# The residual of the state-space stage added by an identity product on TensorE

### What is the reference?

```python
x = x + ssm(layernorm(x))                 # the stage that is touched
# ssm(hidden):
mu, var = mean(hidden), var(hidden)
hn = (hidden - mu) / sqrt(var + 1e-5) * ln_w + ln_b
x, gate = split(hn @ in_w.T + in_b)       # 512 channels each
x = silu(conv4(x))                        # causal, per channel
dt_raw, b, c = split(x @ xp_w.T)          # 64, 16, 16
dt = softplus(dt_raw @ dtp_w.T + dtp_b)
state_t = exp(dt_t * a) * state_{t-1} + (dt_t * x_t) * b_t   # 512 x 16 states
y_t = sum_n(state_t * c_t) + D * x_t
return hidden + (y * silu(gate)) @ out_w.T + out_b
```

### Which lines change?

The addition to X leaves VectorE. TensorE waits for base and adds it into the bank of the output projection with one product with the identity for each of the two tiles of 128 tokens; ScalarE copies the finished sum to X, in the same slot in which VectorE added, and signals `x_done` itself.

```diff
@@ ScalarE, tail
                         nc.scalar.activation(yT[:, m, :], ps_out[:, m % 2, :], ACT.Identity).then_inc(y_ready, 1)
+                if t == T_ADD:
+                    act.wait_ge(out_ready, i + 1)
+                    nc.scalar.activation(X[:, bass.ds(i * TT, TT), :], ps_out[:, :, :], ACT.Identity).then_inc(x_done, 1)
@@ VectorE, tail
-                if t == T_ADD:
-                    dve.wait_ge(out_ready, i + 1)
-                    dve.wait_ge(base_ready, i + 1)
-                    there = X[:, bass.ds(i * TT, TT), :]
-                    nc.vector.tensor_tensor(there, there, ps_out[:, :, :], ALU.add).then_inc(x_done, 1)
@@ TensorE, tail
                     pe.wait_ge(out_w_loaded, 16)
+                    pe.wait_ge(base_ready, i + 1)
                     for r in range(TT):
                         nc.tensor.matmul(ps_out[:, r, :], one0[R_OUT, 0:P], brow[R_OUT, 0:D], start=True, stop=False)
+                        base = X[:, bass.ds(i * TT + r, 1), :].rearrange("p a d -> p (a d)")
+                        nc.tensor.matmul(ps_out[:, r, :], ident[:, :], base, start=False, stop=False)
                         for m in range(MC):
                             mm = nc.tensor.matmul(ps_out[:, r, :], yT[:, m, r * P:(r + 1) * P], out_w[:, m, :],
                                                   start=False, stop=(m == MC - 1))
```

### Where does the old version spend its time?

How to read it: one execution, slowest core, us unless ns; L and a number is a source line. 1 busy time by engine, 2 the same in 40 slices (tenths; PEclk the granted TensorE clock), 3 DMA queues, 4 the chain that set the end, 5 groups by cost and what they waited for, 6 DMA issues and landing times. The chain is left out here.

```text
span 3436.9 us, 60308 instructions
## 1 busy us (share of the span) xinstructions
PE 2871.8 (84%) x21562; PEld 2064.8 (60%) x21563; DVE 2347.2 (68%) x5371; ACT 1673.8 (49%) x3170; POOL 1140.5 (33%) x772
## 2 busy tenths in 40 slices
PE   5888888888868997477589999999978978987997
PEld 3666565656546665244355555555446657876887
DVE  5999999999982543799756666666334536653565
ACT  3666666666642443345324545555334535642332
POOL 2888888888840000000000000000000102234665
PEclk9989999999977998788779999999678989968999
DMA  3212111111210001000110111111021330044553
GB/s 127 99 50 93 55 80 68 68 80 56 92 60 26 16 16 42 10 1 1 34 22 12 21 21 21 21 21 21 1 68 29 58 53 17 1 154 173 192 192 127
DMA packets 59717, 197.32 MB, mean 57 GB/s; under 512 B 12607, under 2 KB 36927, under 8 KB 49511
## 3 DMA queue, kind: packets, MB, share of 16 engines
q1 hardware_dynamic: 54215, 179.91, 16.5%
q0 software_dynamic: 5280, 14.44, 1.2%
HBM read 153.46 MB, written 15.36 MB: 49 GB/s over the span
## 5 line engine op out<-in xcount | busy, mean ns | idle before, releaser
L360 POOL TENSOR_TENSOR mamba_u<-mamba_dtx,mamba_bc 128x1024 f32<-128x1024 f32 x256 | 598.7, 2362 | 144.1 <-PE mamba_ps_y L623 144.0
L446 ACT ACTIVATE mamba_ps_decay<-mamba_dt,mamba_a 128x256 f32<-128x256 f32 x1024 | 426.3, 463 | 218.5 <-DVE mamba_hc L533 152.5
L524 DVE TENSOR_TENSOR_SCAN mamba_ps_decay<-mamba_ps_decay,mamba_u 128x1024 f32<-128x1024 f32 x192 | 439.4, 2288 | 11.1 <-POOL mamba_u L360 11.1
L1792 ACT ACTIVATE self_prob<-self_ps_t 128x1024 f32<-128x1024 f32 x256 | 255.5, 1023 | 216.1 <-DVE self_ps_t L1901 173.1
L2019 PE MATMUL self_ps_s<-self_qk 16*128 16x256 f32 x1968 | 301.4, 426 | 54.5 <-DVE self_top L1890 47.8
L2045 PE MATMUL self_ps_t<-self_qk 20*128 20x256 f32 x2048 | 315.2, 436 | 0.8 <-ACT self_prob L1792 0.8
L1890 DVE CUSTOM_DVE_ANT_0 self_sums<-self_ps_s,self_bias 128x256 f32<-128x256 f32 x492 | 179.3, 421 | 157.0 <-PE self_ps_s L2019 142.9
L1730 POOL TENSOR_TENSOR self_ao<-self_part 128x512 f32<-128x512 f32 x16 | 20.4, 1274 | 798.3 <-DVE self_part L1918 798.3
L2019 PEld LDWEIGHTS self_ps_s<-self_qk 16*128 16x128 f32 x1968 | 180.1, 197 | 151.7 <-DVE self_top L1890 94.0
L1223 ACT ACTIVATE cross_prob<-cross_ps_t 120x1024 f32<-120x1024 f32 x128 | 130.9, 1024 | 267.7 <-PE cross_ps_t L1475 267.7
L1315 DVE TENSOR_REDUCE cross_top<-cross_ps_s 128x8 f32<-128x960 f32 x128 | 148.2, 1158 | 159.3 <-PE cross_ps_s L1443 159.3
(11 more groups left out here) (423 smaller groups left out, 6459.3 us busy)
## 6 DMA issues: line engine op xcount, KB each, us to landing
mamba_bc<-mamba_rows SPq DMA_DIRECT2D x32, 2048.0 KB, 9.4
dealt<-in_moe_w_dram SPq DMA_DIRECT2D x39, 1024.0 KB
self_qk<-self_stage SPq DMA_DIRECT2D x128, 96.0 KB, 3.8
cross_q<-cross_q SPq DMA_DIRECT2D x32, 224.0 KB, 2.8
experts_got<-rows SPq DMA_DIRECT2D x39, 128.5 KB, 2.3
X<-in_x_dram SPq DMA_DIRECT2D x4, 1024.0 KB, 8.6
cross_q<-cross_topT SPq DMA_DIRECT2D x256, 2.0 KB
scratch<-X SPq DMA_DIRECT2D x16, 256.0 KB, 6.7
```

The lines of the kernel that those rows point to most:

```text
L360: nc.gpsimd.tensor_tensor(u[:, g % NU, :, :], dtx[k][:, m:m + 1, :].broadcast_to([P, Q, N]), bc[k][:, Q * q:Q * (q + 1), :], ALU.mult).the ...
L446: ins = nc.scalar.activation(decay_of(g)[:, s, :], dt[k][:, m, :], ACT.Exp, scale=a[:, m, Q * q + s:Q * q + s + 1])
L524: nc.vector.tensor_tensor_scan(flat(h_of(g)), flat(decay_of(g)[:, :, :]), flat(u[:, g % NU, :, :]), 0.0, ALU.mult, ALU.add).then_inc(h_rea ...
L1792: nc.scalar.activation(prob[n % RING][:, 2 - 2 * e:4 - 2 * e, :, :].rearrange("p j a n -> p j (a n)"), ps_t[1 - e][:, :, :], ACT.Exp).then ...
```

### How fast was the old version?

| What | Value |
|---|---|
| median of 3 runs | 3436.9 us (3432.48 to 3440.86) |
| the profiled execution, its own time | 3439.06 us |
| its span | 3436.9 us |
| busy over the span | PE 2871.8, DVE 2347.2, ACT 1673.8, POOL 1140.5 us |
| 400 to 600 us, of 200 us | PE 166.84, DVE 191.11, ACT 138.90, POOL 171.31 us; granted clock 0.93 |
| last addition to X of the stage starts | 1000.4 us |
| addition to X on VectorE | 16 x 676 ns |

### Did it help?

Slower: a run takes 0.92% more time than it did.

The changed kernel took 3463.5 us (median of 4 runs, 3446.0 to 3478.7) against 3434.7 us (median of 4, 3429.2 to 3440.9): ratio 1.0092, 95% interval 1.0053 to 1.0130, slower. The profiled execution is the fastest of the four.

A forecast was written before the change was run, and what follows sets the result against it. The prediction took the stage to be bound by a loop in which VectorE waits for GpSimd and GpSimd for TensorE; 15 batches times 1.0 us plus some 1 us gave +16 us, 3453 us; predicted 3452 us, range 3442 to 3459.

The forecast's parts named there:

- VectorE isn't the bound, and its 0.68 us are worth nothing: State-space stage: VectorE waits for GpSimd, GpSimd for TensorE; taking 0.68 us per batch off VectorE only lengthens its wait.
- The copy on ScalarE fits in: ScalarE has 1.88 us idle behind the copy's place, so a copy of about 0.6 us fits.
- The products cost 1.0 us per batch: TensorE ahead of slot 8's sum: two identity products at 0.50 us each, arriving whole at slot 15's scan.
- The batch grows by the products' time alone: Stage total: 15 batches times 1.0 us and some 1 us behind the last batch, +16 us.
- VectorE's work is the bound after all and its relief counts: Rival: slack at u 15 is given back, 16 x 0.68 us saved, 3426 us; faster by over 0.2% had chance 0.08.
- TensorE's wait for the last write to X (`x_done`), which now ends earlier, would absorb some of the delay: In-between case: TensorE's `x_done` wait, 0.7 us per batch, absorbs part of the delay; about 3443 us, no separate chance.

### Why it is slower, and why the prediction was right in the way and wrong in the size

**The main cause.** The stage works through each batch in 16 slots. Two identity products on TensorE stand ahead of its sum of slot 8. GpSimd waits for that sum before it writes the input term u of slot 12, and works from there without a pause to u of slot 15, for which VectorE's scan waits. Measured from the point where VectorE hands over the convolution's result, GpSimd's start moved from 12.19 to 13.06 us, and the scan of slot 15 from 26.24 to 27.10. Alone, with the addition left on VectorE, these products made the state-space stage end at 1020.5 us, like the whole change (1019.9), against 1001.1 before. In a place behind that sum, where TensorE waits anyway, the same products left it at 1001.4 us. So their place costs, not the work itself. The wait for the residual (base) that came with them costs nothing: with the wait kept and the products left out the stage ended at 1001.2 us.

**"VectorE isn't the bound, and its 0.68 us are worth nothing": right.** VectorE was busy 191 us of 200. The relief of VectorE and the copy on ScalarE without the products gave a stage end of 1001.2 us and the same batch of 58.1 us; VectorE's wait for GpSimd ahead of the scans into PSUM grew from 7.0 to 11.5 us in 500 us. The Trainium skill, page "Perfetto Trace Analysis", section "Identifying the Most-Contended Engine", names the engine of highest occupancy as the one to work on first. Here the measurement differs: the fullest engine waited about twice per batch for an engine busy 86% of the time, and relief of it bought nothing.

**"The copy on ScalarE fits in": right.** It took 0.58 us, and with and without it the stage ends within 0.6 us of the same time.

**"The products cost 1.0 us per batch": somewhat too much.** They cost 0.87 us up to GpSimd's start and 0.86 up to the scan of slot 15. The 0.50 us for one was the mean over four products in a row; put into a longer row each added 0.43. Times 16 batches this is 14 of the stage's 18.8 us, where the prediction had 16.

**"The batch grows by the products' time alone" (15 batches times 1.0 us, and 1 us at the end): the step that failed.** The sum put a change of TensorE's clock at nothing. The mean batch grew by 1.30 us, from 58.08 to 59.38, and 0.4 us of that is the granted clock. Once per batch TensorE waits for VectorE and ScalarE near the batch's end, and its clock falls to half, 1.2 GHz. Before, the fall settled into one place, and the input projection behind it took 5.4 us in every batch from 445 us on. With the change the fall lies elsewhere from batch to batch: the projection takes 5.1 to 6.7 us and the stretch around it 18.57 to 20.18 us, in a pattern that comes back after five batches. This part is the clock's and nothing else's: the stretch is the projection's time plus 13.44 to 13.47 us in every batch of both kernels, and the projection's time multiplied by its granted clock is 3.7 us in every one. Over the 14 batches the projections took 4.5 us more, which with the products' 14 makes up the stage's 18.8 within half a microsecond. The mean clock of 213 to 912 us went from 0.94 to 0.91. With the same products behind the sum it stayed at 0.94. The Trainium skill, page "TensorE: Matmul & The Clock Gate", Part 1, states that the array's clock is gated to half or passed whole by how busy TensorE has been, and that the point at which it rises at a kernel's start differs from run to run. Of the two levels the trace agrees (0.50 and 1.00 in whole stretches). Why the fall keeps its place in one loop and wanders in the other no run here shows.

**The total: outside the range, and by more than the stage explains.** The forecast was 3452 us, range 3442 to 3459; the first four runs had a median of 3463.5, 28.8 us over before, where the stage gives 18.8. The stage alone would have given 3453.5 us, inside the range. That this is so near the forecast is in part luck: 2 us too much for the products stood against 4.5 us left out for the clock. What put the median outside the range is the other 10 us, and their cause stays open. Ten further runs of the same kernel had a median of 3452.5 us, inside the range and 17.1 over that of 25 runs of the kernel before. That is about what the stage explains, and gives no sign that the change adds anything behind the stage; all fourteen together have a median of 3456.6 us. In the eight traces taken, what follows the stage took 2417 to 2436 us, longest in the kernel before. The 10 us are most likely scatter of the later stages with TensorE's clock (those four runs: 0.895 for a span of 3443.8 us, 0.890 for 3457.5, 0.888 for 3465.2, 0.882 for 3476.6), but only the fastest of them has a trace, so that isn't shown. The range left no room for it: 25 runs of the kernel before lay between 3410 and 3448 us, where the first three had covered 8 us.

**The rivals in the prediction.** That VectorE's work is the bound after all and its relief counts (3426 us) is ruled out by the kernel with the relief and the copy but without the products, whose stage ended at 1001.2 us. That TensorE's wait for the last write to X (`x_done`), which now ends earlier, would absorb some of the delay did not happen: that wait, 6.5 us in 500 before, vanished, and the stretch up to the scan of slot 15 still grew by as much as GpSimd's start.

**What stays open.** Whether some other order of TensorE's list avoids the delay. With the whole output projection one slot later the stage ended at 1038.0 us, since TensorE then waited for GpSimd's product by C, and ScalarE and VectorE for TensorE. And with bias products out in exchange for the identity products, the stretch to the scan of slot 15 shrank by 0.81 us, but a fall of the clock in another place gave it back, and the stage ended at 1000.4 us.

### What carries over to other kernels?

Before work is moved from a full engine to one with more room, follow each wait of the full engine back to the engine that really releases it: if the work lands in that one's list ahead of the release, it costs its whole time, and the relief buys a longer wait. Several engines in order, tied in a ring, have a place for each piece of work and not only a sum; the same two products cost 19 us in one slot and nothing three slots later. A change that shifts TensorE's waits in a loop can move a fall of its clock onto other products (here 0.4 us per batch), so allow for some tenths of a microsecond per turn on top of the work itself, and for the scatter of the stages behind.

### What was not expected of the hardware?

- The position of the clock's fall locks to the loop in one kernel (0.94 in each batch from 275 us to 855 us) and wanders in another, with 1.3 us more per batch, in a cycle of five batches (58.6, 60.1, 59.0, 60.2, 59.1 us) that two executions of the change both show.
- A projection shortened by 0.8 us put a wait of 1.28 us ahead of the gate projection, and that projection then ran at half clock (3.78 us for 1.98). TensorE had come earlier to that place and left it later.
- Over 16 products in a row the time multiplied by the granted clock is a constant: 3.67 to 3.70 us in every batch of eight traces, while the time itself went from 5.1 to 6.8 us.
- One and the same kernel scatters by 30 us and more from run to run, and the longer spans go with the lower mean clock of TensorE (0.907 for 3407.8 us, 0.892 for 3445.4 in the kernel before).
